# Two semaphore waits ahead of one VectorE instruction of an LSTM step change places

**Trace summary.** How to read it: one execution, slowest core, us unless ns; L and a number is a source line. 1 busy time by engine, 2 the same in 40 slices (tenths; PEclk the granted TensorE clock), 3 DMA queues, 4 the chain that set the end, 5 groups by cost and what they waited for, 6 DMA issues and landing times.

```text
span 1222.8 us, 56196 instructions; the slowest of 8 cores (1214.4 to 1223.3 us)
## 1 busy us (share of the span) xinstructions
PE 1064.8 (87%) x22268; PEld 901.9 (74%) x22268; DVE 861.8 (70%) x6982; ACT 576.4 (47%) x3189; POOL 11.1 (1%) x26
## 2 busy tenths in 40 slices
PE   6598888898868888888999999998999899997875
PEld 2377777776645555558999999897899898876764
DVE  1677777777767878877777777777777677777445
ACT  2345445334455556555555554333456554333641
POOL 1000000000000000000000000000000000000000
PEclk9555555555555555555555555555555555555787
DMA  8400000000399979957132332101124332110750
GB/s 273 135 3 3 3 3 3 3 3 23 84 261 277 267 227 283 299 196 260 72 140 83 131 137 110 71 4 72 38 109 173 145 144 103 72 72 2 236 183 3
DMA packets 39732, 143.86 MB, mean 118 GB/s; under 512 B 4440, under 2 KB 5096, under 8 KB 31021
## 3 DMA queue, kind: packets, MB, share of 16 engines
q1 hardware_dynamic: 39197, 139.63, 34.3%
q0 software_dynamic: 272, 0.66, 0.2%
HBM read 114.84 MB, written 25.43 MB: 115 GB/s over the span
## 4 chain that ended last, share of the span: by engine, by line
PE 48%; DVE 20%; issue 12%; ACT 9%; DMA 8%; SPq 1%; DVEq 1%; POOL 0%; POOLq 0%
PE DP L1454 11%; DMA EW<-in_factors 6%; PE LGA L1383 6%; PE AP L1454 6%; PE LGA L1388 5%; PE LGB L1388 4%; PE LGB L1383 4%; DVE H L868 4%; ACT TC L611 3%; PE LGO L1388 3%; PE LGO L1383 3%; DVE EW L1323 3%; ACT TG L606 2%; DVE XP L978 2%; ACT TOG L608 2%
## 5 line engine op out<-in xcount | busy, mean ns | idle before, releaser
L606 ACT ACTIVATE TG<-LGA 128x3 f32<-128x3 f32 x512 | 88.3, 173 | 492.8 <-DVE LGA L857 492.4
L1383 PE MATMUL LGA<-H,WL 128*128 128x1 f16 x3072 | 200.7, 167 | 52.5 <-DVE H L868 48.1
L1383 PEld LDWEIGHTS LGA<-H,WL 128*128 128x128 f16 x3072 | 161.4, 105 | 70.8 <-DVE H L868 66.8
L868 DVE SCALAR_TENSOR_TENSOR H<-TOG,TC 128x1 f16<-128x1 f32 x1024 | 119.2, 159 | 120.3 <-ACT TC L611 119.1
L1383 PE MATMUL LGB<-H,WL 128*128 128x1 f16 x3072 | 194.4, 165 | 0.7 <-issue 0.7
L611 ACT ACTIVATE TC<-DC 128x1 f32<-128x1 f32 x1024 | 161.9, 199 | 16.3
L1383 PEld LDWEIGHTS LGB<-H,WL 128*128 128x128 f16 x3072 | 161.3, 104 | 0.8 <-issue 0.8
L1388 PE MATMUL LGA<-H,WH 128*128 128x2 f16 x3072 | 158.8, 167 | 0.9 <-issue 0.3
L1388 PE MATMUL LGB<-H,WH 128*128 128x2 f16 x3072 | 153.1, 165 | 2.4 <-issue 2.4
L1396 PEld LDWEIGHTS LGA<-XP,IDH 128*128 128x128 f16 x512 | 66.9, 131 | 114.0 <-ACT TG L606 84.6
L857 DVE TENSOR_REDUCE LGA<-LGA 128x3 f32<-128x6 f32 x512 | 94.1, 184 | 79.0 <-PE LGA L1388 70.9
(11 more groups left out here) (283 smaller groups left out, 2642.7 us busy)
## 6 DMA issues: line engine op xcount, KB each, us to landing
EW<-split_weights SPq DMA_DIRECT2D x66, 1024.0 KB, 7.4
EW<-in_stream SPq DMA_DIRECT2D x48, 512.0 KB, 5.8
split_weights<-EW SPq DMA_DIRECT2D x48, 512.0 KB, 7.7
EW<-in_factors SPq DMA_DIRECT2D x32, 256.0 KB, 6.7
EW<-in_factors SPq DMA_DIRECT2D x8, 512.0 KB, 13.9
EW<-in_resident SPq DMA_DIRECT2D x8, 512.0 KB, 13.5
EW<-in_tmpw SPq DMA_DIRECT2D x6, 256.0 KB, 8.8
EW<-in_resident SPq DMA_DIRECT2D x2, 256.0 KB, 13.4
```

Of the source, the lines that this page charges most:

```text
L606: A_.activation(TG[:, 4 * c:4 * c + 3], (LGA, LGB)[c][:, 8:11], ACT.Tanh, scale=1.0 / 128).then_inc(l_gate[c], 1)
L868: V.scalar_tensor_tensor(h16[:, c, 0:1], TOG[:, c:c + 1], 1.0, TC[:, c:c + 1], ALU.add, ALU.mult).then_inc(l_hi[c], 1)
L1383: ins = PE.matmul(bank[:, 2 * k:2 * k + 1], wh(WL, c, at + k), h[:, 2 * c:2 * c + 1], start=False, stop=False)
```

**Timings so far.**

| | us |
|---|---|
| time before, median of 3 runs (lowest to highest) | 1235.88 (1229.38 to 1242.98) |
| the profiled execution's own time | 1225.76 |
| its span on the page (all cores) | 1222.8 (1214.4 to 1223.3) |
| busy on the page: TensorE / its weight loads / VectorE / ScalarE | 1064.8 / 901.9 / 861.8 / 576.4 |
| share of the chain that ended last: TensorE, VectorE, "issue", ScalarE, DMA | 48%, 20%, 12%, 9%, 8% |

**Computes.**

```python
def step(carry, xp_t):
    prev_h, prev_c = carry
    h_bar = xp_t + prev_h @ Wh
    i = jax.nn.sigmoid(h_bar[:, 0:Hdim])
    f = jax.nn.sigmoid(h_bar[:, Hdim:2 * Hdim])
    o = jax.nn.sigmoid(h_bar[:, 2 * Hdim:3 * Hdim])
    g = jnp.tanh(h_bar[:, 3 * Hdim:4 * Hdim])
    next_c = f * prev_c + i * g
    next_h = o * jnp.tanh(next_c)
    return ((next_h, next_c), next_h)
...
x = x + _L1_ffn_ref(_L1_cond_ref(x, cond_1024, L1_cond_Wx, L1_cond_Wh, L1_cond_b), ...)
```

**Modification.** The first state instruction of a step needs the o gates' tanh (l_gate[2]) and the tanh of the first half of the cell (l_tanh[0]). Before, the wait for the o gates' tanh is written ahead of the loop over the halves, and so ahead of that for the cell's tanh. After, the wait for the cell's tanh is written first and that for the o gates' tanh second. The second half's instruction has one wait in both, and nothing else differs.

```diff
-                dve.wait_ge(l_gate[2], n)
                 for c in range(C):
                     dve.wait_ge(l_tanh[c], n)
+                    if c == 0:
+
+                        dve.wait_ge(l_gate[2], n)
                     V.scalar_tensor_tensor(h16[:, c, 0:1], TOG[:, c:c + 1], 1.0, TC[:, c:c + 1], ALU.add, ALU.mult).then_inc(l_hi[c], 1)
```

**Estimate beforehand.** The recurrence was taken to bound the kernel only where TensorE waits for the state: 191 steps at 0.04 to 0.07 us give 8 to 13 us, taken as 9, so 1236 - 9 = 1227 us, 8 times in 10 between 1215 and 1239.

**Outcome.** Change in run time: -0.62%.

The kernel after takes 1223.38 us (median of 22 runs, 1218.13 to 1234.63), the one before 1230.37 us (22 runs, 1226.58 to 1243.54). The ratio is 0.9938, with a 95% interval of 0.9913 to 0.9962: 7 to 8 us less.

The account below looks back on a forecast made before the run.

Parts of the forecast that it names:

- Which wait is the separate one: Ahead of the first state instruction: the second-written of two waits is its own VectorE instruction; hand-over 0.10 us against 0.03.
- A wait that is passed early costs nothing: Ahead of the state: the o gates' tanh is done before the cell's, so its wait costs nothing wherever it stands.
- the gain, 0.04 to 0.07 us: At the state as a whole, per bound step: less than the first half's 0.07 us, as the second awaits its own tanh.
- the 191 steps in which TensorE waits for the state: In the recurrence: of 512 steps, those where TensorE's weight loads waited for the state's first instruction, 66.7 us in all.
- The allowance for the stream: Over the bound steps: DMA waits (8% of the chain) or TensorE's own work cut 8 to 13 us to 9 us.
- The way to a slower kernel: At the state: cell's wait stays separate, o gates' passed behind it, 0.06 us in 191 steps; 1247 us; over 1% slower 0.08.
- That both waits sit in one sequencer instruction: Ahead of the first state instruction: one sequencer instruction holds both waits, order changes nothing, 1236 us; no separate chance given.

**Why the prediction was right, and which parts missed.**

The main cause of the 0.6%: before, VectorE's wait for the cell's tanh was an instruction of its sequencer that stood between that tanh and the state; after, the state's instruction itself waits for the tanh. The hand-over fell from 103 to 33 ns. The instruction that works on both halves of the state came 48 ns earlier where the two halves' tanhs end 93 ns apart and 10 ns earlier where they end 130 ns apart, and 154 of the 511 step-to-step times became 35 to 60 ns shorter, 7.3 us together.

**Which wait is the separate one.** The prediction read from a single line of the chain of waits, the sequencer's at the line of the tanh's wait, that of two waits the first written rides on the arithmetic and the second is an instruction of its own. The traces bear it out: they name the semaphore that each instruction waits for, the state's instruction carries the wait written first in both kernels, the separate wait now ends 41 ns before the cell's tanh (median), where it ended 58 ns after it, and the sequencer's instruction has left the chain. The rule is one for two waits: of four, one rode on the arithmetic, and the other three made two separate instructions, one of which held two of them.

The Trainium skill, "Perfetto Trace Analysis", section "Identifying Dependency Chains", says that an instruction that waits on several engines may have EventSemaphore instructions put ahead of it. The trace agrees: VectorE ran 515 of them both before and after, one a step and three more. The Trainium skill, "Perfetto Trace Analysis", section "Per-engine timelines", has a separate wait hold the sequencer, which decodes the next instruction only afterwards, while an arithmetic instruction sits decoded in a queue until its semaphore comes. The runs agree: 103 ns with the separate wait behind the tanh, 32 to 33 ns with it ahead.

**A wait that is passed early costs nothing.** That was the reason why the change should gain and not only move a cost. It costs nearly nothing: with no wait for the o gates the kernel took 0.9947 of the time before, with the change 0.9938, intervals that overlap; outside steps 112 to 270, in which factors and weights stream in, the kernel without the wait is 1.5 to 2.3 us faster, 4 to 7 ns a step.

**Which steps gain, and how much.** Here the prediction missed. It let the gain, 0.04 to 0.07 us, arise in the 191 steps in which TensorE waits for the state. By the step-to-step times (median of the eight cores), 202 steps have TensorE's products come after an idle time of over 30 ns. Of these, 111 became over 35 ns shorter (median 48), but 61 only 5 to 20 ns and 30 nothing; and 73 others, in which TensorE does not wait that long, became over 35 ns shorter too. Two things cut the gain in a waiting step. Where the second half's tanh ends 130 ns behind the first, the second half would have been late with either order, and the state as a whole gains some 10 ns. And in some steps another way sets the time: at 300 us, in the stretch from which the prediction read its hand-over, TensorE waited for the state for 0.46 us, but the step's length was that of ScalarE's and VectorE's weight splitting, which go around the state, and it stayed at 2.06 to 2.07 us.

That the second half and not the first sets a step that hangs on the state is shown by a run: with the second half's tanh as the second wait, and the first half's still first, the steps outside 112 to 270 took 15.5 us more than after the change, although the first half kept its 32 ns.

**The sum.** 191 waiting steps at 0.04 to 0.07 us made 8 to 13 us, of which 9 were taken; measured were 7 to 8 (0.62% of 1230). That it came so near is in part luck: the steps were not the right ones, and those counted that gained little were made up for by those not counted. The time, 1227 us, was also reckoned from 1236, the median of three runs, where 22 runs give 1230. The 202 waiting steps gave 7.4 us in all, and the 309 others 0.2, as gains and losses nearly cancel in them. Of the waiting steps, 50 lie in steps 112 to 230, where the factors stream in, and gave 2.4 us; the 68 others of the same stretch took 3.7 us back, 14 of them by 0.14 to 1.2 us each. Steps 112 to 270 took 338.1 us before and 339.2 after, in one execution each. The allowance for the stream was therefore too small: the prediction named the waits for DMA as a reason for taking less than the full gain but kept part of the gain there, and none is seen there.

**The rivals.** The way to a slower kernel, that the tanh's wait would stay separate and the other be passed behind it, did not occur: no separate wait stands behind the tanh any more. That both waits sit in one sequencer instruction, so that their order changes nothing, is ruled out for two waits by the same trace. With four waits one sequencer instruction did hold two, and with the cell's tanh among them it ended 43 ns after that tanh.

**What to carry to other kernels.**

Where one instruction has to wait for two things, see in the chain of waits whether a sequencer's instruction stands between the last of them and the work; if so, write the wait that ends last so that the arithmetic carries it (here the first written), and the one that is passed earlier as the separate one. It was worth 70 ns for one hand-over here, some 48 ns in the steps that gained most, and some 10 ns or nothing in the others. Work out the gain at the instruction that the next engine waits for last, and over the steps that this path sets: that an engine waits in a step does not show it, as another path may be as long.

**What the runs showed of the hardware that was not expected.**

Adding separate waits to VectorE's program went with slower transfers in steps that had none of them. With two more waits in steps before 112 and from 270 on, steps 112 to 270 took 350.2 us against 341.9 with the change (cores 0 to 3; 356.2 against 339.2 by all eight), 256 KB of factors landed in 8.1 to 9.7 us against 6.6 to 8.0 (medians by core), and the kernel was 1.0084 of the time before; with the two more waits in steps 112 to 270 alone, these took 340.1 us, and the kernel 0.9932. By the means of eight cores the kernels with 869 to 1027 separate waits took 349 to 362 us there, those with 3 to 673 took 338 to 341; there is one trace of each, and single cores overlap. The cause was not found: the instruction queues moved 3.60 MB in both, so the bytes of instructions alone do not account for it, and length of the program and place of the data change together. An experiment that adds instructions to a kernel with a DMA-bound stretch should therefore be read by stretches, and not by its total.
